# Value products of the attention with the probabilities stationary, and another order of the first loads

## The diff under test

The stationary operand of a value product was the head's values with ones (128x17), and the transposed probabilities (128 columns) streamed; four heads wrote to four strips of 32 partitions. Now the transposed probabilities are stationary and the 17 columns of values stream, so that queries lie on partitions. The copies of the output to SBUF, the eight transposes back per batch and the clearing of two banks go. VectorE waits for the value products themselves. Apart from that, the query weights are loaded second in SyncE's queue, the first expert's weights only after ScalarE has split the query weights, the angles are computed three steps later, and the first splits of expert weights on GpSimd stand one round later.

```diff
             sp.dma_start(x_sb[0][:], x[0]).then_inc(x_in[0], 16)
+            sp.dma_start(w_raw[:, 0:2048], wq).then_inc(w_in["q"], 16)
             sp.dma_start(const[:], cf).then_inc(small_in, 16)
...
-            load_w(g, 0)
...
-                if r in (1, 4):
-                    split_w1(pool, r // 3)
-                if r in (2, 5):
-                    split_w2(pool, r // 3)
-                    load_after_split(pool, r // 3 + 1)
+                if r == 0:
+                    pool.wait_ge(w_hi_done, 1)
+                    load_w(nc.gpsimd, 0)
+                if r in (2, 4):
+                    split_w1(pool, r // 4)
+                if r in (3, 5):
+                    split_w2(pool, r // 4)
+                    load_after_split(pool, r // 4 + 1)
...
-                        a.activation(ot[0][:].rearrange("p c n -> p (c n)"), bank[6][:], ACT.Copy)\
-                            .then_inc(ot_done[0], 1)
...
-                        a.activation(ot[1][:].rearrange("p c n -> p (c n)"), bank[7][:], ACT.Copy)\
-                            .then_inc(ot_done[1], 1)
...
                         h = (2 * (v // 4) + i // 2) * 8 + (v % 4) * 2 + i % 2
-                        last = nc.tensor.matmul(bank[6 + v // 4][32 * i:32 * i + HD + 1, (v % 4) * P:(v % 4 + 1) * P],
-                                                v_one[j][:, h, :], soft_t[v % 2][:, i, :], start=True, stop=True)
+                        at_col = 32 * ((v % 4) * 4 + i)
+                        last = nc.tensor.matmul(bank[6 + v // 4][:, at_col:at_col + HD + 1],
+                                                soft_t[v % 2][:, i, :], v_one[j][:, h, :], start=True, stop=True)
...
-            def tail(u, b, j, n):
-                if u in (0, 2):
-
-                    pe.wait_ge(ot_done[u // 2], b + 1)
-                    four_transposes(bank[6 + u // 2], ot[u // 2][:].rearrange("p c n -> p (c n)")).then_inc(ot_mm, 1)
...
-                    if u == 4:
+                    if u == 7:
                         first_angles()
-                    if u == 7:
                         split_weights(0, "q")
...
-                    dve.wait_ge(ot_mm, 2 * b + k + 1)
+                    dve.wait_ge(pv_mm, b * GROUPS + 4 * (k + 1))
```

More of the change, by code:

```diff
@@ L283, in phase_a @@
         attn = t("attn", [P, HEADS, HD])
-        ot0, at_hi = twice(st, "ot0", "at_hi", [P, DC, P])
-        ot1, at_lo = twice(st, "ot1", "at_lo", [P, DC, P])
-        ot = (ot0, ot1)
+        at_hi, at_lo = t("at_hi", [P, DC, P], F32R), t("at_lo", [P, DC, P], F32R)
         proj = attn[:].rearrange("p h d -> p (h d)")
@@ L345, in phase_a @@
         passed_v, passed_p, passed_sp = sem("passed_v"), sem("passed_p"), sem("passed_sp")
-        ot_done, half_read = [sem(f"ot_done{k}") for k in range(2)], sem("half_read")
-        ot_mm, psum_zeros = sem("ot_mm"), sem("psum_zeros")
+        half_read = sem("half_read")
         TAIL_STEPS, GATE_STEPS = 6, 7
@@ L385, in one_round @@
                     if isinstance(b, int) and b == 0:
-                        for name, w in (("q", wq), ("kv", wkv), ("o", wout)):
+                        for name, w in (("kv", wkv), ("o", wout)):
                             a, z = parts[name]
@@ L502, in _ @@
             a.activation(tanh2[:], gate2[:], ACT.Tanh).then_inc(tanh_done, 1)
-            act.wait_ge(angles, 7)
-            a.activation(sincos[:], turn[:], ACT.Sin).then_inc(sincos_done, 1)
             def split_weights(name):
@@ L513, in first_work @@
                 if u == 0:
+                    act.wait_ge(angles, 7)
+                    a.activation(sincos[:], turn[:], ACT.Sin).then_inc(sincos_done, 1)
                     split_weights("kv")
@@ L659, in values @@
                         need(pe, half_read, b)
-                        if isinstance(b, int) and b == 0:
-                            pe.wait_ge(psum_zeros, 2)
                     if v == 4:
@@ L755, in one_round @@
                         probs(at, u)
-                    if at(TAIL) and u == 2:
-                        tail(u, *at(TAIL))
                     if at(PROJECT):
@@ L762, in one_round @@
                     if at(TAIL):
-                        if u == 0:
-                            tail(u, *at(TAIL))
                         if u == 7:
@@ L826, in first_work @@
                         dve.wait_ge(sincos_done, 1)
-                    if u == 2:
-                        for k in range(2):
-                            v.memset(bank[6 + k][:], 0.0).then_inc(psum_zeros, 1)
                 if at(PROJECT) and at(PROJECT)[0] == 1:
```

## What the kernel has to compute

```python
logits = jnp.einsum('bqhd,bkhd->bhqk', q, k) * scale
w = jax.nn.softmax(logits, axis=-1)
attn = jnp.einsum('bhqk,bkhd->bqhd', w, v)
attn = attn.reshape(b, n, N_HEADS * HEAD_DIM)
return attn @ Wout + bout
```

## Where the time went without the edit

| | before |
|---|---|
| time, median of 3 (range) | 1595.58 us (1594.48 to 1597.95) |
| profiled execution: time, span | 1597.99 us, 1596.1 us |
| PE busy in the span | 1490.1 us (93%) |
| DVE, ACT, POOL busy | 719.6, 493.7, 672.9 us |
| PE busy, granted clock, 0 to 20 us | 1.09 us, 1.00 |
| 20 to 40, 40 to 60, 60 to 80 us | 14.08, 16.76, 19.50 us at 0.81, 0.76, 0.75 |
| DMA in the first 20 us | 337 GB/s |

### One profiled run, no edit

The page is one execution under the profiler, slowest core; times in us unless marked ns, Lnnn a source line. Parts: engine busy times, 40 slices in busy tenths (PEclk is TensorE's granted clock), DMA queues, the critical chain, the costliest instruction groups (busy, mean ns, idle before and its releaser), DMA issues.

```text
span 1596.1 us, 32053 instructions
## 1 busy us (share of the span) xinstructions
PE 1490.1 (93%) x8986; PEld 1264.8 (79%) x8987; DVE 719.6 (45%) x1523; ACT 493.7 (31%) x982; POOL 672.9 (42%) x1135
## 2 busy tenths in 40 slices
PE   3999999999999947999999999999999999899997
PEld 2666666666666637999999999999999999788896
DVE  3577767677777542222222222222222222155555
ACT  3344444344434302222222222222222222111111
POOL 4537644344443330466442444444344400644442
PEclk9799999999999658999999999999999999999999
DMA  4201331113212235333233334333343322355654
GB/s 170 82 31 71 140 127 70 70 70 108 103 70 74 95 127 172 135 131 120 91 134 134 134 134 134 134 134 129 133 133 130 118 96 87 106 164 173 191 174 129
DMA packets 76009, 190.01 MB, mean 119 GB/s; under 512 B 10451, under 2 KB 12500, under 8 KB 73268
## 3 DMA queue, kind: packets, MB, share of 16 engines
q1 hardware_dynamic: 54260, 99.28, 18.9%
q0 software_dynamic: 21696, 90.06, 16.1%
HBM read 116.80 MB, written 72.50 MB: 119 GB/s over the span
## 4 chain that ended last, share of the span: by engine, by line
PE 70%; DVE 14%; issue 6%; ACT 3%; POOL 2%; another core or an unknown queue 2%; DMA 1%; SPq 1%; DVEq 0%; ACTq 0%; POOLq 0%
PE bank L1343 32%; PE bank L1377 17%; PE bank L612 9%; PE bank L1313 3%; PE bank L637 3%; DVE smax L882 3%; PE bank L1354 3%; DVE soft L885 2%; PE bank L650 1%; DVE tree L1442 1%; PE bank L619 1%; ACT soft_t L529 1%; POOL w_lo L209 1%; DVE x L930 1%
## 5 line engine op out<-in xcount | busy, mean ns | idle before, releaser
L1343 PE MATMUL bank<-w_hi,x_hi 128*128 (+1 forms) x1144 | 291.5, 336 | 1.6 <-POOL w_lo L209 1.6
L1343 PE MATMUL bank<-w_lo,x_hi 128*128 (+1 forms) x1144 | 279.3, 325 | 0.0
L1343 PE MATMUL bank<-w_hi,x_lo 128*128 (+1 forms) x1144 | 279.1, 325 | 0.0
L205 POOL CAST w_hi<-w_raw 128x352 fp32r<-128x352 f32 x144 | 62.7, 487 | 450.7 <-PE bank L1343 450.7
L1285 ACT ACTIVATE silu<-bank 128x352 f32<-128x352 f32 x143 | 66.5, 465 | 473.5 <-PE bank L1343 454.8
L1433 DVE SCALAR_TENSOR_TENSOR act<-silu,row_w,bank 128x352 f32<-128x352 f32 x111 | 64.4, 580 | 321.3 <-ACT silu L1285 307.2
L1343 PEld LDWEIGHTS bank<-w_lo,x_hi 128*128 128x128 f32 x1144 | 201.8, 190 | 0.0
L1343 PEld LDWEIGHTS bank<-w_hi,x_lo 128*128 128x128 f32 x1144 | 201.5, 189 | 0.0
L1343 PEld LDWEIGHTS bank<-w_hi,x_hi 128*128 128x128 f32 x1144 | 194.8, 190 | 1.9 <-POOL w_lo L209 1.9
L1377 PE MATMUL bank<-w_hi,a_hi 128*128 (+3 forms) x429 | 171.9, 401 | 7.8 <-DVE a_lo L1421 7.8
L1377 PE MATMUL bank<-w_hi,a_lo 128*128 (+3 forms) x429 | 169.9, 396 | 0.0
(11 more groups left out here) (184 smaller groups left out, 2412.8 us busy)
## 6 DMA issues: line engine op xcount, KB each, us to landing
xr<-expert_rows SPq DMA_DIRECT2D x111, 264.0 KB
y_rows<-y SPq DMA_DIRECT2D x111, 256.0 KB, 2.0
w_raw<-in_w POOLq DMA_DIRECT2D x18, 1408.0 KB, 6.8
w_raw<-in_w POOLq DMA_DIRECT2D x18, 512.0 KB, 8.0
x_sb<-in_x SPq DMA_DIRECT2D x16, 256.0 KB
x_res<-in_x SPq DMA_DIRECT2D x16, 256.0 KB
x_rows<-x SPq DMA_DIRECT2D x16, 256.0 KB, 3.2
x_rows<-row SPq DMA_DIRECT2D x16, 256.0 KB, 2.7
```

Source lines behind the costliest of these rows:

```text
L1343: last = nc.tensor.matmul(to[:, 0:WIDTH], xx[jt][:, d, :], w[d][half][:, cols], start=(d == 0 and xx is x_hi and w is w1_hi), stop=(d == D ...
```

## Expected

The prediction took TensorE to bound the attention stage, where the change acts. Its terms, 70 - 16 - 20 - 5 - 1 = +28 us, gave 1623 us, range 1604 to 1645, with a 0.88 chance of slower.

## Measured

Run time went up by 7.4%.

The kernel takes 1715.95 us after the change (1701.5 to 1722.4, 9 runs) against 1596.31 us before (1593.91 to 1598.58, 10 runs). The ratio is 1.074, with a 95% interval of 1.0712 to 1.0767: slower by about 120 us. The profiled execution after the change took 1708.79 us, with a span of 1706.9 us.

The account below looks back on a forecast made before the run.

Parts of the forecast that it names:

- TensorE bounds the attention stage: Attention stage, 240 to 320 us: TensorE is the limit, busy 75.88 of 80 us at a granted clock of 0.96.
- a group of value products: Attention stage: four heads, eight records at 0.11 us each, take about 0.90 us instead of 0.35, 0.55 more.
- the rank product of the routing: Nearest row of the same form, two matmuls recorded as four: 257.89 to 258.34, so 0.11 us per record.
- the longer value products: Attention stage: 0.55 us more per group, 16 batches of 8 groups, adds 70 us.
- the transposes that go: Attention stage: two sets of four transposes per batch, up to 0.52 us each, are removed, saving 16 us.
- idle time that is filled: Attention stage: TensorE idles about 25 us, of which the value groups were let swallow 20 us.
- the earlier start: Kernel start: query weights land before 8 us instead of 14.8, but angles delay VectorE, so only 5 us saved.
- the tail: Last batch: its end loses a copy and a transpose, saving 1 us.
- The strongest way to the other side: Attention stage: loads hide, groups cost 0.45 us, value products add 13 us; ends at 1587 us; chance of faster 0.08.

## Review

### Why the prediction was wrong

The forecast was 1623 us (1604 to 1645), slower by 28 us; measured were 1715.95 us. The direction was right, the size was not. Even the direction owes little to the forecast sum: when the new value products streamed up to 128 columns each and the clock stayed at 0.97, the kernel was only 0.5% slower than before (ratio 1.0051, 1.002 to 1.0082).

The main cause of the outcome is the clock of TensorE. After the change it fell to half, 1.2 GHz, again and again during the attention stage: the mean granted clock from 80 to 520 us was 0.79, against 0.98 before. When the same kernel streamed up to 128 columns per value product instead of 17, with the same stationary loads in the same order, the clock was 0.97 and the kernel took 1603.69 us. So 1715.95 - 1603.69 = about 112 us of the loss of about 120 us go when TensorE streams more between its loads. In the profiled executions the first expert product comes 106 us earlier with 128 columns (612.90 against 719.14 us), so nearly all of it is won in the attention stage. An estimate from the clock alone is of that size: a span of 1706.9 us at a mean clock of 0.895 falls short of full clock by 179 us, the span of 1600.2 us with 128 columns at 0.965 by 56 us, which is 123 us apart, where the spans are 106.7 us apart.

Step by step:

- That TensorE bounds the attention stage was right: it was busy 75.88 of 80 us between 240 and 320 us before, and 79.23 of 80 after.
- That a group of value products (four heads, recorded as eight instructions) takes 0.90 us instead of 0.35 was right at full clock: 0.90 us from start to start, and 0.91 us with 128 columns. At half clock it took 1.57 us. The forecast price came from a product of the same form already in the trace, the rank product of the routing. The Trainium skill ("TensorE: Matmul & The Clock Gate", section "LDWEIGHTS (loading the stationary operand)") puts a load at its columns divided by 1.2 GHz, whatever the contraction; an estimate by that is 8 x 107 ns = 0.86 us for a group. The trace agrees at full clock with 0.90 us; at half clock it has 1.57 us, and there the measurement decides.
- The step that failed is the sum: 70 us for the longer value products, less 16 for the transposes that go, 20 for idle time that is filled, 5 for the earlier start and 1 for the tail, which gives +28 us. All its terms were priced at the clock of before, 0.96, as if the change left it alone; no term and no rival dealt with the clock. The change replaced 0.35 us of dense streams (four products beside each other, 128 columns each) by 0.90 us in which 17 columns stream per load, 128 times. The missing term is about 112 us, four times the whole sum.
- The other terms were together too high. At an almost unchanged clock (0.97 in both), the new products with 128 columns (1603.69 us) cost 10 us over the kernel before with only the other order of the first loads (1593.59 us), where 70 - 16 - 20 = 34 us had been forecast, or 33 with the tail. By the starts of the transposes of the head outputs, 14 rounds (one batch each) took 33.2 us each in the mean against 32.2 us, +14.6 us in all, and the last one 25.9 against 30.3 us, -4.4 us, of which the cause stays open.
- Where the forecast was too high, the traces of these two runs show for the 14 rounds, by TensorE's time from start to start: the value products took 65.3 us more, the transposes that went had taken 15.0 us, idle time fell by 21.6 us (24.1 to 2.6), and all other work took 14.1 us less. The first three are near the forecast, whose shares for 14 rounds are 61, 14 and 17.5 us. The fourth had no term. Of it 9.6 us lie right ahead of the value groups, where one instruction held TensorE for 0.22 us in the mean with the old products and for 0.14 us with the new ones. The forecast's own row had it: the four transposes ahead of an old value group took 0.52 us (262.75 to 263.27), those ahead of a new one take 0.44 us (255.74 to 256.18 with 128 columns). So an old group cost about 0.09 us more than the 0.35 us that were counted. The other 4.5 us are spread over many instructions.
- The start was right: with the earlier query weights, the later expert weights and the later angles alone, the kernel before gained 5 us, as forecast (ratio 0.9961, 0.9947 to 0.9976). After the change the first projection started at 16.43 instead of 20.43 us.
- The strongest way to the other side had been that the loads hide behind other products and a group costs 0.45 us. Nothing of that showed: a group took 0.90 us.

Idle time did not lower the clock. Between 88 and 104 us after the change TensorE was busy in all of 16 us, and the clock went from 1.00 to 0.50. In the 5 us ahead of the fall it did transposes, scores and two groups of value products, each of eight stationary loads with 17 columns. And from 80 to 520 us TensorE was idle for only 2.5 us in all after the change, against 23.3 us before at the higher clock. Full use without pause doesn't explain it either, since with 128 columns TensorE was busy 79.70 of 80 us at a clock of 0.98 (80 to 160 us). Nor does the loss of the old, dense streams alone: when products of the new form were added to the whole kernel before, which kept its own, the clock fell to 0.90 (80 to 520 us) and the time rose to 1724.4 us. By what rule the chip sets the clock, these runs don't tell.

The Trainium skill ("TensorE: Matmul & The Clock Gate", section "Part 1: The HAM clock gate") has the clock at two levels, the low one as the default which activity releases. The trace agrees as far as the levels go, with windows at 0.50 and 1.00. The Trainium skill (same page, table under "Why this matters for your kernels") ties drops in mid-kernel to idle gaps between matmuls; here the clock fell at a busy share of 100%, and the measurement decides.

### What to carry to other kernels

A busy TensorE can still lose half its clock (0.50 at 4.00 of 4 us busy here): when a change turns long streams into many stationary loads with few columns, price it a second time at the lower clock, and read the granted clock of the stage as well as its busy share. Exchange of stationary and moving operand is worth a look only with what streams afterwards in mind: here groups of 0.90 us with 17 columns made the kernel about 112 us slower than groups of 0.91 us with 128. And even with the clock held up the exchange gained nothing: the kernel before with only the other order of the first loads was the fastest of all, at 1593.59 us. Where more columns leave the time of a group as it is, as here, they can hold the clock up (0.97 against 0.79), which makes streaming useless data a cheap test for this cause.

### What the runs showed of the hardware that was not expected

The period of a round differs from round to round after the change, and in an order that comes back. From the starts of the transposes of the head outputs (timeline, after):

```profile
205.34 0.63 PE L607 MATMUL bank<-const,attn 128*128 128x128 f32 x4 [0.23 <-ACT gexp L588]
...
253.21 0.64 PE L607 MATMUL bank<-const,attn 128*128 128x128 f32 x4
...
287.57 0.63 PE L607 MATMUL bank<-const,attn 128*128 128x128 f32 x4 [0.22 <-ACT gexp L588]
```

One round took 47.9 us and the next 34.4 us, with the same work; the granted clock was 0.64 in the first and 0.95 in the second. The following rounds took 37.4, 37.5, 39.8, 42.1 and again 47.9 us, then 34.3. With 128 columns streamed a round took 34.0 us at the same place:

```profile
245.39 0.60 PE L607 MATMUL bank<-const,attn 128*128 128x128 f32 x4
...
279.39 0.60 PE L607 MATMUL bank<-const,attn 128*128 128x128 f32 x4
```

So the loss comes in single stretches at the lower clock, and a round with few of them is nearly as short as one with 128 columns. The scatter of the runs would fit that: 1.2% after the change (1701.5 to 1722.4 us), 0.3% before; no run tests it. Loads of stationary data follow the clock too: the eight loads and products of a value group took 0.90 us at full and 1.57 us at half clock.
